# Head values as split products of 256 columns, with negations and high halves on ScalarE

## The diff under test

- `values` (TensorE): both heads of a pair come from one product of 256 columns, and a block is two query blocks instead of one head. Row 0 stays fp32 (two products per block). In rows 1 to 7 each is three split products with the halves `n_hl` and `x_hl`, six instructions a block. The blocks stand at u = 2 and u = 3 of every step; none is at u = 7 any more.
- `wv` gets a second copy, chosen by the step's parity; ScalarE's two value copies move to u = 2 and u = 3.
- The negated maximum goes from VectorE to ScalarE, ahead of each exponential.
- High halves (casts) of `mt`, `n` and the layer 1 weights are made by ScalarE, GpSimd only subtracts. `n_hl` is new: one subtraction of 256 columns a step at u = 7 of row 1. In row 7 six of the eight weights are split at other places, the last two behind the last unit.
- The bias product is one bf16 product of three partitions (the bias as the sum of three bf16 parts) instead of a fp32 one; GpSimd makes the parts in the setup and SP spreads them with three transfers.

```diff
-        bo_row = sb("bo_row", [1, 1, C])
+        bo_parts = sb("bo_parts", [1, 3, C], BF16)
+        bo_hml = sb("bo_hml", [3, 1, C], BF16)
...
-        wv = sb("wv", [P, NT, 2, C])
+        wv = sb("wv", [P, 2, NT, 2, C])
...
-            return 4 * it + {"keys1": 2, "values0": 3}[name]
+            return 4 * it + {"keys0": 1, "keys1": 2, "values0": 3, "values1": 4}[name]
...
+        V1_AT = ((2, 1), (2, 6), (4, 1), (4, 6), (6, 1), (6, 6))
...
+            sp.wait_ge(bo_split, 1)
+            for i in range(3):
+                sp.dma_start(bo_hml[i:i + 1, 0, :], bo_parts[:, i, :]).then_inc(bo_spread, 16)
...
+            def split_n(it):
+                pool.wait_ge(n_high, it + 1)
+                pool.tensor_tensor(n_hl[:, it, 1, :], n_all[:, it, :, :].rearrange("p k c -> p (k c)"), n_hl[:, it, 0, :],
+                                   ALU.subtract).then_inc(n_split, 1)
 
             def split_v1(e):
-                split([v1_hl(e, w) for w in range(2)], v1[e]).then_inc(v1_split.sem, 1)
+                pool.wait_ge(v1_high, e + 1)
+                pool.tensor_tensor(v1_hl(e, 1), v1[e], v1_hl(e, 0), ALU.subtract).then_inc(v1_split.sem, 1)
...
             normalise(B, 0, -1)
+            pool.wait_ge(*misc_done(B - 1, NIT - 1, "values1"))
+            for e in range(6, E1):
+                split_v1(e)
...
-            def values(b, it, k):
-                act.wait_ge(av_done.sem, av_done.at(b, it * UNITS + (k - 1) * NT))
-                evacuate(b, it, f"values{k}", wv[:, :, k, :]).then_inc(misc_free.sem, 1)
+            def values(b, it, j):
+                if b or it > 1:
+                    act.wait_ge(av_done.sem, av_done.at(b, (it - 1) * UNITS))
...
+                evacuate(b, it, f"values{j}", wv[:, it % 2, 2 * j:2 * j + 2, :, :].rearrange("p t k c -> p (t k c)")
+                         ).then_inc(misc_free.sem, 1)
...
+                act.wait_ge(top_done.sem, top_done.at(b, n))
+                act.activation(nmax[:, t:t + 1], top8[:, t, 0:1], ACT.Copy, scale=-1.0).then_inc(nmax_ready.sem, 1)
                 act.wait_ge(nmax_ready.sem, nmax_ready.at(b, n))
...
-                        if u == 3 or (u == 7 and it + 1 < NIT):
-                            values(b, it, int(u != 3))
+                        if u in (2, 3):
+                            values(b, it, u - 2)
...
-                dve.wait_ge(top_done.sem, top_done.at(b, n))
-                dve.tensor_scalar(nmax[:, t:t + 1], top8[:, t, 0:1], -1.0, None, ALU.mult
-                                  ).then_inc(nmax_ready.sem, 1)
...
-            def values(b, it, k, guard):
-                return misc(b, it, f"values{k}", guard, [(t * C, C, xnT[:, t * P:(t + 1) * P], n_all[:, it, k, :], True, True)
-                                                         for t in range(NT)])
+            def values(b, it, j, guard):
+                if b == 0:
+                    both = n_all[:, it, :, :].rearrange("p k c -> p (k c)")
+                    return misc(b, it, f"values{j}", guard, [(i * 2 * C, 2 * C, xnT[:, (2 * j + i) * P:(2 * j + i + 1) * P], both,
+                                                              True, True) for i in range(2)])
+                if b == 1:
+                    pe.wait_ge(n_split, it + 1)
+                return misc(b, it, f"values{j}", guard,
+                            [(i * 2 * C, 2 * C, x_hl[:, m, (2 * j + i) * P:(2 * j + i + 1) * P], n_hl[:, it, w, :], n == 0, n == 2)
+                             for i in range(2) for n, (w, m) in enumerate(PARTS)])
...
-                                pe.matmul(sa[:, :], ones_row[:, :], bo_row[:, :, :].to_broadcast([1, NT, C]),
+                                pe.matmul(sa[:, :], ones_h[0:3, :], bo_hml[:, :, :].to_broadcast([3, NT, C]),
                                           start=True, stop=False, skip_group_check=True)
```

More of the change, by code:

```diff
@@ L684, in _ @@
             ins.then_inc(mem_scaled_ready, 1)
+            for i in range(3):
+                part = pool.tensor_copy(bo_parts[:, i, :], bo_row[:, 0, :])
+                if i < 2:
+                    pool.drain()
+                    pool.tensor_tensor(bo_row[:, 0, :], bo_row[:, 0, :], bo_parts[:, i, :], ALU.subtract)
+                    pool.drain()
+            part.then_inc(bo_split, 1)
             pool.wait_ge(routed0, 1)
@@ L693, in scatter0 @@
                     in_=xn_all[:, r, (n % NT) * C:(n % NT + 1) * C], in_offset=None).then_inc(scattered0, 16)
[L695 to L702, removed]
-            def split_m(it, k):
-                split([mt_hl[:, it, k, w, :] for w in range(2)], mt_all[:, it, k, :]).then_inc(mt_split, 1)
+            def split_m(it, k):
+                pool.wait_ge(mt_high, 2 * it + k + 1)
+                pool.tensor_tensor(mt_hl[:, it, k, 1, :], mt_all[:, it, k, :], mt_hl[:, it, k, 0, :], ALU.subtract
+                                   ).then_inc(mt_split, 1)
+            def split_n(it):
+                pool.wait_ge(n_high, it + 1)
+                pool.tensor_tensor(n_hl[:, it, 1, :], n_all[:, it, :, :].rearrange("p k c -> p (k c)"), n_hl[:, it, 0, :],
+                                   ALU.subtract).then_inc(n_split, 1)
             def split_v1(e):
-                split([v1_hl(e, w) for w in range(2)], v1[e]).then_inc(v1_split.sem, 1)
+                pool.wait_ge(v1_high, e + 1)
+                pool.tensor_tensor(v1_hl(e, 1), v1[e], v1_hl(e, 0), ALU.subtract).then_inc(v1_split.sem, 1)
             def next_g(it, k):
@@ L822, in row @@
                             split_m(it + 1, int(u == 5))
+                        if b == 1 and it + 1 < NIT and u == 7:
+                            split_n(it + 1)
                         if b == 1 and 1 <= it * UNITS + u <= PICKS:
@@ L1004, in keys @@
                 evacuate(b, it, f"keys{k}", k_hl[:, 0, k, NM:KEYS]).then_inc(key_high.sem, 1)
-            def values(b, it, k):
-                act.wait_ge(av_done.sem, av_done.at(b, it * UNITS + (k - 1) * NT))
-                evacuate(b, it, f"values{k}", wv[:, :, k, :]).then_inc(misc_free.sem, 1)
+            def values(b, it, j):
+                if b or it > 1:
+                    act.wait_ge(av_done.sem, av_done.at(b, (it - 1) * UNITS))
+                if b == 1 and it == 0 and j == 0:
+                    for half in range(2):
+                        act.wait_ge(y0_stored[half], 16 * (GROUPS0 // 2))
+                evacuate(b, it, f"values{j}", wv[:, it % 2, 2 * j:2 * j + 2, :, :].rearrange("p t k c -> p (t k c)")
+                         ).then_inc(misc_free.sem, 1)
             def exps(b, n, u):
@@ L1094, in row @@
                             gate_tanh_of(0)
+                        if b == 1 and it + 1 < NIT and u in (1, 4):
+                            high_m(it + 1, int(u == 4))
+                        if b == 1 and it + 1 < NIT and u == 6:
+                            high_n(it + 1)
+                        if b == B - 1 and (it, u + 1) in V1_AT:
+                            e = V1_AT.index((it, u + 1))
+                            high_v1(e, misc_done(b, 2 * (e // 2) + 1, "values1"))
             x_turned(0)
@@ L1121, in _ @@
                     x_highs(1)
+            act.wait_ge(up0_ps, DUOS0)
+            high_m(0, 0)
+            high_m(0, 1)
+            high_n(0)
             row(1, rest)
@@ L1126, in _ @@
                 turned(B, u + 1, u)
+            for e in range(6, E1):
+                high_v1(e, misc_done(B - 1, NIT - 1, "values1"))
             def high(n):
@@ L1861, in attend @@
                 k = u % UNITS // NT
[L1862 to L1863 removed]
+                if k == 0 and t in (0, 2):
+                    pe.wait_ge(*misc_left(b if u >= 0 else b - 1, u // UNITS % NIT, f"values{t // 2}"))
                 pe.wait_ge(attnT_ready.sem, attnT_ready.at(b, n))
@@ L1961, in row @@
                         scores(b, v + 1, v)
-                        if u == 3:
-                            guard = values(b, it, 0, guard)
-                        if u == 7 and it + 1 < NIT:
-                            guard = values(b, it, 1, guard)
+                        if u in (2, 3):
+                            guard = values(b, it, u - 2, guard)
                         if it == 0 and u < 3:
@@ L1987, in row @@
                             guard = keys(b, it, 1, guard)
-                        if u == 4:
-                            guard = keys(b, it + 1, 0, guard) if it + 1 < NIT else values(b, it, 1, guard)
+                        if u == 4 and it + 1 < NIT:
+                            guard = keys(b, it + 1, 0, guard)
                         if it == 4 and u == 7:
```

47 lines of the change are left out of this document (27 added, 20 removed).

## The computation

```python
dots = jnp.einsum('bhid,bhjd->bhij', q, k) * scale
...
dots = jnp.einsum('bhij,hk->bkij', dots, pre_proj)
...
dots = jnp.where(causal[None, None], mask_value, dots)
top = jax.lax.top_k(dots, SPARSE_TOPK)[0]
thresh = top[..., -1:]
dots = jnp.where(dots < thresh, mask_value, dots)
attn = jax.nn.softmax(dots, axis=-1)
attn = jnp.einsum('bhij,hk->bkij', attn, post_proj)
out = jnp.einsum('bhij,bhjd->bhid', attn, v)
...
return out @ Wo + bo
```

## The kernel as it stood

| | |
|---|---|
| median of three runs | 1477.1 us (1472.53 to 1477.37) |
| the profiled execution's own time | 1476.34 us |
| its span, first to last instruction | 1474.6 us |
| instructions | 32466 |
| TensorE busy | 1362.4 us, 92% |
| VectorE busy | 1087.3 us, 74% |
| ScalarE busy | 801.1 us, 54% |
| GpSimd busy | 855.3 us, 58% |
| mean granted TensorE clock | 0.983 of full speed |

### Its profile

One profiled execution on the slowest core, in us unless ns is written; L12 is line 12 of the kernel. 1 busy time (PEld: TensorE's weight loads), 2 busy tenths in 40 slices (PEclk: granted clock), 3 DMA queues, 4 the chain that ended last, 5 costly groups with the idle time before them and its releaser, 6 DMA issues.

```text
span 1474.6 us, 32466 instructions
## 1 busy us (share of the span) xinstructions
PE 1362.4 (92%) x10047; PEld 1197.6 (81%) x10047; DVE 1087.3 (74%) x3675; ACT 801.1 (54%) x1721; POOL 855.3 (58%) x1694
## 2 busy tenths in 40 slices
PE   5999998998999999999999999999999999899964
PEld 5548888887888889889888988988898889788842
DVE  7817884765878688788878878887887778554765
ACT  3645664544556566656566665665666566432321
POOL 5247884444776655745656574565557576633562
PEclk9999999999999999999999999999999999999997
DMA  7026002424200000000000000000000000022221
GB/s 250 12 77 213 23 23 81 125 78 128 71 18 3 18 16 9 18 12 9 8 14 16 8 18 12 9 9 14 15 9 10 19 9 7 10 57 73 63 82 41
DMA packets 70105, 62.25 MB, mean 42 GB/s; under 512 B 10808, under 2 KB 58019, under 8 KB 69938
## 3 DMA queue, kind: packets, MB, share of 16 engines
q1 hardware_dynamic: 61746, 44.96, 10.1%
q0 software_dynamic: 8192, 15.23, 3.6%
HBM read 32.88 MB, written 25.17 MB: 39 GB/s over the span
## 4 chain that ended last, share of the span: by engine, by line
PE 66%; DVE 14%; POOL 7%; issue 6%; ACT 3%; POOLq 2%; DMA 1%; DVEq 1%; SPq 0%
PE sa L1867 13%; PE sc L1845 11%; PE mb L1874 10%; PE tr L1856 7%; DVE kept L1385 4%; PE sc L1704 4%; PE sc L1804 3%; DVE top L1375 3%; POOL attn L789 3%; PE mb L2083 2%; PE sc L1847 2%; PE sa L1709 1%; PE tr L1709 1%; POOL x_slots L758 1%; PE sc L2071 1%
## 5 line engine op out<-in xcount | busy, mean ns | idle before, releaser
L789 POOL TENSOR_SCALAR attn<-kept,rden 128x128 f32<-128x128 f32 (+3 forms) x512 | 291.1, 568 | 343.5 <-DVE rden L1389 283.7
L1375 DVE MAX8 top<-sc 128x8 f32<-128x144 f32 (+3 forms) x512 | 263.1, 514 | 155.9 <-PE sc L1847 154.9
L1845 PE MATMUL sc<-k_hl,x_hl 128*128 128x272 f32 (+3 forms) x1920 | 373.0, 314 | 3.2 <-DVE k_hl L1367 1.7
L1867 PE MATMUL sa<-wv,attnT 128*128 128x128 f32 x2560 | 372.6, 277 | 0.0
L1020 ACT ACTIVATE attnT<-tr 128x128 f32<-128x128 f32 (+3 forms) x512 | 223.9, 437 | 270.1 <-PE tr L1856 258.9
L1867 PEld LDWEIGHTS sa<-wv,attnT 128*128 128x128 f32 x2560 | 328.5, 193 | 6.1 <-issue 6.1
L1014 ACT ACTIVATE ex<-sc,nmax 128x144 f32<-128x144 f32 (+3 forms) x512 | 277.5, 542 | 102.3 <-DVE nmax L1377 95.4
L1845 PEld LDWEIGHTS sc<-k_hl,x_hl 128*128 128x128 f32 x1920 | 283.4, 191 | 23.8 <-issue 13.5
L1385 DVE SCALAR_TENSOR_TENSOR kept<-sc,top,ex 128x144 f32<-128x144 f32 (+3 forms) x512 | 289.5, 565 | 2.0 <-issue 1.4
L1856 PE MATMUL tr<-ident,attn 128*128 128x128 f32 x1280 | 231.3, 279 | 42.8 <-POOL attn L789 40.3
L1856 PEld LDWEIGHTS tr<-ident,attn 128*128 128x128 f32 x1280 | 139.4, 142 | 56.3 <-POOL attn L789 51.6
(11 more groups left out here) (332 smaller groups left out, 1943.7 us busy)
## 6 DMA issues: line engine op xcount, KB each, us to landing
x_slots<-sg SPq DMA_DIRECT2D x1, 4608.0 KB, 17.1
y_slots<-wv SPq DMA_DIRECT2D x18, 256.0 KB, 2.3
x_slots<-sg SPq DMA_DIRECT2D x1, 2560.0 KB, 17.6
y_pick<-x_slots SPq DMA_DIRECT2D x10, 256.0 KB, 2.8
fb<-L_ffn_b SPq DMA_DIRECT2D x2, 1024.0 KB, 9.6
attn<-x_slots SPq DMA_DIRECT2D x8, 256.0 KB, 3.1
arena<-L_attn_x SPq DMA_DIRECT2D x8, 256.0 KB, 3.2
fb<-L_ffn_W SPq DMA_DIRECT2D x8, 256.0 KB, 6.4
```

What stands on the lines that cost most here:

```text
L789: pool.tensor_scalar(dst, src[:, NM:NM + P * (t + 1)], rden[:, t:t + 1], 1.0, ALU.mult, ALU.mult).then_inc(attn_ready.sem, 1)
L1375: dve.max(top8[:, t, :], src).then_inc(top_done.sem, 1)
L1845: pe.matmul(dst[:, lo:hi], x_hl[:, a, t * P:(t + 1) * P], k_hl[:, m, k, lo:hi], start=(i == 0), stop=(i == 2 and hi < w), skip_group_check ...
L1867: ins = pe.matmul(sa[:, t * C:(t + 1) * C], src[:, j * P:(j + 1) * P], wv[:, j, k, :], start=False, stop=False, skip_group_check=True)
```

## Timing with the edit

Faster: a run takes 1.7% less time than it did.

The changed kernel takes 1449.3 us (median of four runs, 1448.31 to 1451.5) beside 1474.9 us (four runs) for the kernel before: a ratio of 0.983 (0.980 to 0.985), so 1.7% shorter, with all of the interval below 1. The profiled execution took 1448.76 us, its span is 1447.0. The forecast was 1458, its range 1439 to 1472. Counted as a gain, 18 us were forecast and 25.6 measured (27.6 between the two profiled executions), and the sections that follow say where the 8 to 10 us between them come from.

What follows compares the result with a forecast made beforehand. TensorE's own queue was taken to bound the eight rows. Gains of 27.1 (queue) + 9 (VectorE) + 4 (row 7) = 40.1 us, less 22 given back, made 18: 1476.3 - 18 = 1458 us, range 1439 to 1472.

Steps and rivals of the forecast that it cites:

- the relief of VectorE: Negated maximum moved to ScalarE: shorter chains behind TensorE's waits, 1.3 us a row in seven rows, 9 us gained.
- give-back: New waits from moving the value blocks: 14 + 12.6 + 4 = 30.6 us, taken at 22 because waits overlap.
- Values: Rows 1 to 7, TensorE's value blocks as six split products: 0.18 us saved a block, 20.2 us in all.
- Bias: Once a row, one bf16 instruction on TensorE replaces two fp32 ones: 1.12 to 0.26 us, 6.9 us in all.
- The guard: First value block at unit 2 waits for VectorE's low keys: 2.0 us a row, 14 us lost (0 to 19).
- light half: Units 4 to 7, unit 7 without its block: TensorE waits for normalised weights, 1.8 us a row, 12.6 us lost.
- third term: The negated maximum's move off VectorE: chains behind TensorE's present waits shorten by 0.12 to 0.3 us each.
- Row 0: Fp32 values bring 0; without the block at unit 7, GpSimd's scatters make weights 0.58 us late, 4 us lost.
- Row 7 and the high halves: Row 7, casts leave GpSimd: 4 us gained (2 to 7), TensorE's 1.83 us wait gone, last two splits covered.
- (c): Rival: ScalarE becomes the late engine at units 2 and 3, so the kernel gets slower, 1488 us; chance 0.07.
- (a): Rival: nothing is given back by the move, plain steps keep slack, 1436 us; chance 0.14.
- (b): Rival: given back in full plus 3 to 8 us, or six products cost what eight did, 1466 to 1475; chance 0.23.

Runs made afterwards that it cites:

- before_nmax_scalar: The kernel before with one edit, the negated maximum moved from VectorE to ScalarE: 1455.0 us, ratio 0.988.
- block_ahead: The changed kernel with value blocks at units 3 and 7 (the latter the next step's second block) instead of 2 and 3: 1429.5 us.
- casts_on_gpsimd: The changed kernel with the high halves of layer 1's eight weights cast by GpSimd again, at the changed places: 1452.8 us, one run.
- ahead_late_wait: Value blocks at units 3 and 7, and TensorE waiting for layer 1's last two split weights only before their product: 1429.1 us against 1429.5.
- tail_moved: The changed kernel with two pieces of VectorE's tail of the row before, and GpSimd's root, moved later in step 1: 1452.3 us, one run.
- nmax_on_vector: The changed kernel with the negated maximum back on VectorE: 1486.5 us, ratio 1.008 to the kernel before.
- values_fp32: The changed kernel with fp32 value products of 256 columns in all rows instead of split ones, at the same units: 1464.6 us, one run.

## Looking back

### Why the prediction was right, and where it was not

The time lies in the range, 9 us from the forecast. The queue was read rightly; what moved the forecast off is one term, the relief of VectorE, and the give-back was right in sum by luck.

**TensorE's queue is the bound:** right. Both terms came through at their size. Values: 0.183 a block by the medians (0.947 + 0.067 to 0.791 + 0.040), 20.5 us for 112, against 20.2 written; nothing in the earlier trace rows measured the block itself, but the six score products at 0.81 and twice 0.38 bounded it, and it lies between. Bias: 1.05 to 0.31 from start to start, 5.9 us against 6.9. Two slips there: 1.12 was busy time, which the last instruction's own length stretches, and the bf16 product with 512 columns is no faster than 0.31, where three split ones had 0.26 each. The Trainium skill ("TensorE: Matmul & The Clock Gate", Wait — 56ns, not 53.3ns?) would give it an estimated 0.22; the row at a granted clock of 1.00 shows 0.31, so the measurement decides against it here.

**The step that failed is the relief of VectorE: 1.3 us a row, 9 us in all, measured 17 us by itself in the kernel before, 23 with the new blocks at units 3 and 7, and 37 in the changed kernel, up to 5 of them clock.** Two reasons can be read. First the size of one: the prediction had the time from the maximum to VectorE's next operation shrink by 0.12. The median over the 128 units of each width went from 0.563 to 0.366 at 272 columns, from 0.695 to 0.499 at 400 and from 0.830 to 0.633 at 528: 0.197 at all three; at 144 columns it is 0.13. An operation that doesn't need the maximum's result starts 0.07 before its end, the negation only 0.03 after (784.55 + 0.44 against 785.02), so more goes than the 0.154 of the earlier trace rows. Second the count: I gave it eight places a row, each once. But VectorE had no idle time in the late steps, so the 0.2 of every unit since its last idle moment adds up, four of them at step 1. That is a reading of the timelines; what the runs show is the sum. The clock, which falls behind the longest of these waits, was in no term.

The Trainium skill's rule ("ScalarE: Activation LUTs", Rules for kernel authors) to multiply on VectorE would have kept the slower kernel. Its reason there is a rate per element in bf16; here, with one column of fp32, the single operation is shorter on VectorE too (0.154 against 0.200 us). But VectorE makes up 14% of the chain and ScalarE 3%, and that decided.

**What the move gives back:** 22 written, 20 measured, by two errors that cancel. The guard was read rightly: 1.3 and 0.6 in steps 1 and 2, 2.4 us in row 4, where the prediction had 1.0 + 0.7 + 6 x 0.05 = 2.0. Its light half (12.6) did not come: the waits ahead of the transposes fell from 4.8 to 2.8 in row 4, and relief alone (before_nmax_scalar) has 2.9. The reckoning took the slack of unit 7 from before and subtracted the block, but left out what its own third term would give to the same chain: the normalised weights stand behind VectorE's masking, and that came sooner with each negation gone. The waits that were named around unit 7 of steps 2, 5 and 7 are not there: row 4 has 0.1 behind step 2, 0.1 behind step 5 and none behind step 7 (the 0.3 inside it, at unit 6, was there before), and the 0.6 that the kernel before had behind step 5 is gone. The long ones are those of step 6, behind GpSimd's scatters, which were there before. The discount for waits paid twice, taken from 30.6 to 22, hid the error; that the sum then fits is luck.

**Row 0:** no gain from queue or VectorE was forecast and 4 us of loss; its length is the same 249.1. The bias's 0.7 and the relief were eaten, 2.3 us more behind the causal products. block_ahead shows 2 of them come from the move.

**Row 7 and the high halves:** the forecast was 4 us, and the 1.83 wait of the earlier trace rows gone. The stretch is 5.1 shorter, but the queue's own terms (16 x 0.183 and 0.74) are 3.7 of that. The rest can't be put down to the casts: before_nmax_scalar, which leaves casts and splits where they were, is 7.4 shorter than the kernel before in this stretch, and the clock has a part in both. In the profile before, the 14 products behind the last transposes ran at a granted clock of 0.51 and took 3.12 us; after, they took 2.01. The casts' own price is the 1.9 of casts_on_gpsimd, half of the 4 forecast. The last transposes wait 0.35 instead of 1.83; the ones ahead of them still wait 0.94 (1.16 before). "Covered", said of the last two splits, was wrong. The end of row 7, GpSimd, then TensorE:

```profile
1254.01 0.69 POOL L801 TENSOR_SCALAR attn<-kept,rden 128x512 f32<-128x512 f32 x1 [0.40 <-PE tr L1900]
1254.68 0.28 POOL L806 TENSOR_SCALAR attn_mem<-kept,rden 128x16 f32<-128x16 f32 x1
1256.71 2.49 POOL L722 TENSOR_TENSOR w_hl<-hh,w_hl 128x512 fp32r<-128x512 f32 x2 [1.76 <-ACT w_hl L1082]
```

```profile
1254.76 0.66 PE L1900 MATMUL tr<-ident,attn 128*128 128x128 f32 x4 [0.35 <-POOL attn L801]
1255.25 2.01 PE L1911 MATMUL sa<-wv,attnT 128*128 128x128 f32 x14
1257.09 0.60 PE L1954 MATMUL tr<-ident,attn_mem 128*128 128x128 f32 x4
1259.26 0.64 PE L2113 MATMUL tr<-ident,fb 128*128 128x128 f32 x3 [1.56 <-POOL w_hl L722]
```

GpSimd idles 1.76 us for ScalarE's casts, which queue behind the last exponentials and transposed copies, and only then has its 2.49 us; TensorE waits 1.56 for them. I had the splits' length and left out when they can start. ahead_late_wait shows that it cost nothing in the end: behind it stands another chain.

**The rivals.** (c), ScalarE late at units 2 and 3, did not come: 200 ns a negation and 89 us busy in a row of 126.5. TensorE's table of waits after (total, times, longest), the lines that count:

```profile
PE tr L1900 <- POOL attn L801: 27.9, 43, 1.4
...
PE mb L1918 <- DVE k_hl L1414: 12.5, 19, 1.1
...
PE sc L2171 <- ACT kept L1201: 2.0, 2, 1.6
...
PE tr L1900 <- ACT xnT L1012: 0.8, 5, 0.2
```

The longest that ScalarE ends is in layer 1 (L2171); in the rows of layer 0 it ends at most 1.3 us at any one line (L1753, 0.2 at a time). (a), nothing given back, is what block_ahead is, and 1429.5 is even below its 1436, by the relief's size. (b) is out, as queue and relief came whole. The account in measured terms: 17 (relief alone) + 20.5 + 5.9 (queue) + 2 (casts) - 20 (move) = 25.4, and measured are 25.6. That closeness is luck: each term has 1 to 2 us of its own spread, the terms depend on one another, and against the 1471 to 1474 us that the kernel before took in the later groups the gain is 22 to 24.

### What to carry to other kernels

Before you move a small operation, ask not how long it takes but whose share of the chain it is in: an engine at 74% busy can set the pace of the late steps, and an operation that reads the result just ahead of it costs more there than its own length. When a change has several parts, price the place of the work apart from the work: here the faster products and the lighter VectorE were worth 42 to 45 us, and moving the blocks from units 3 and 7 to 2 and 3 lost 20 of these; the best kernels of this study do the same arithmetic at units 3 and 7. Putting off some of the late engine's work only moved the wait (tail_moved); moving the reader out of its way did away with it (block_ahead). And a wait of TensorE can cost more than its length, when the granted clock falls behind it.

### What the runs showed of the hardware

- On VectorE the negation of a maximum, 0.154 us busy, lengthens the queue by 0.197 us behind maxima of 272, 400 and 528 columns (0.13 behind 144), because it starts 0.03 us behind the end of what it reads instead of 0.07 ahead. The Trainium skill ("VectorE: DVE Perf Modes", Rules for kernel authors) says to minimise the number of operations; this is what one is worth.
- In nmax_on_vector TensorE idled some 1.9 us at the same place of rows 2 to 6; in four of them the granted clock fell to 0.5 (1.2 GHz) behind it, and the row was 1.5 to 2.3 us longer than the fifth.
- ScalarE's copy of a single column with a scale takes 0.200 us.
- Six split products of 256 columns take 0.79 us, 0.13 each, no less than products of 272 columns (0.127 in the groups of three); with two fp32 products of 256 columns instead (values_fp32) a row with its 16 blocks takes 2.4 us more, 0.15 a block.
- One bf16 product of three partitions and 512 columns takes 0.31 us from start to start, more than one of three split products with 512 columns (0.26).
